# Projections of a path attention in layers across two blocks, diagonals on ScalarE, sines on VectorE

## The edit

ScalarE makes the 44 diagonals, 6 before the first film, 2 behind each of the first eight, and the rest before the ninth; GpSimd makes none. In the path attention VectorE multiplies the sines. The first block keeps the beta projection, six of the eight key halves and the low-rank branch; all eight convolutions come first on VectorE, then the rotations, then the norms, which are taken for two groups at once. All slabs have room of their own and are loaded at once. The last two key halves, the eight query halves and the values move into the second block, behind the matrices of batches 0 to 4, and the query product and the right sides of batch 0 come after them. The last group of beta is copied out raw, and its sigmoid is taken later in SBUF. Probabilities, their transposes and the query products lie in buffers that have become free.

```diff
-            for k in range(KD):
-                for n, l in enumerate(by_pe):
-                    nc.gpsimd.tensor_scalar(taps[:, k, n, :], core.ident[:], kernel[:, k, l:l + 1], None, ALU.mult
-                                            ).then_inc(taps_ready, 1)
...
-            for g in range(16):
+
+            def diagonals(lo, hi):
+                for i in range(lo, hi):
+                    k, n = i // len(by_pe), i % len(by_pe)
+                    l = by_pe[n]
+                    a_.activation(taps[:, k, n, :], core.ident[:], ACT.Copy, scale=kernel[:, k, l:l + 1]
+                                  ).then_inc(taps_ready, 1)
+
+            def films_out(g):
                 j, n = FILM[g // 2], g % 2
                 act.wait_ge(film_ps, g + 1)
                 a_.activation(film[:, j // 2, j % 2, n * 512:(n + 1) * 512], ps[:, 4 + g % 4, :], ACT.Identity,
                               bias=front.film_bias[:, j:j + 1], scale=front.gate[:]).then_inc(film_sb, 1)
+
+            made, each = 6, 2
+            diagonals(0, made)
+            for g in range(8):
+                films_out(g)
+                diagonals(made, made + each)
+                made += each
+            diagonals(made, KD * len(by_pe))
+            for g in range(8, 16):
+                films_out(g)
             ln.deviation(act, 0, 4, 0)
...
-                by = lambda a: a.rearrange("p (b t) -> p b t", b=B)
-                for n in range(G):
-                    pool.wait_ge(s_done, n + 1)
-                    g.tensor_tensor(by(ab[:, n, 1, :]), by(ab[:, n, 1, :]),
-                                    core.filter.rotary[:, 1, :].unsqueeze(1).broadcast_to([P, B, T]), ALU.mult
-                                    ).then_inc(turned, 1)
...
+                def halves(lo, hi):
+                    for i in range(lo, hi):
+                        if i == 0:
+                            pe.wait_ge(slab_loaded[0], 16 * G)
+                        if i == 2 * G:
+                            pe.wait_ge(slab_loaded[1], 16 * 2 * G)
+                        if i >= 2:
+                            pe.wait_ge(p_sb, i - 1)
+                        weights, cols, bank = slab_half(i)
                         for c in range(KD):
+                            mm = nc.tensor.matmul(ps[:, bank, :], weights[:, c, :], xnT[:, c, cols],
+                                                  start=(c == 0), stop=(c == KD - 1))
                         mm.then_inc(p_ps, 1)
...
-                low_products(0, 0)
-                low_products(0, 1)
-                slabs(3)
-                low_products(1, 0)
-                slabs(1)
-                low_products(1, 1)
-                slabs(1)
-                low_products(2, 0)
-                slabs(1)
-                low_products(2, 1)
-                slabs(3)
-                low_products(3, 0)
+                for u in range(3):
+                    low_products(u)
+                halves(0, 2)
+                for u in range(3, UNITS - 1):
+                    low_products(u)
+                    halves(u - 1, u)
+                low_products(UNITS - 1)
+                halves(UNITS - 2, 2 * G)
+                halves(2 * G, 2 * G + 3)
                 norms(0)
-                low_products(3, 1)
-                slabs(2)
+                halves(2 * G + 3, 2 * G + 4)
                 spread_norms(0)
-                slabs(1)
                 norms(1)
-                slabs(2)
                 spread_norms(1)
-                slabs(1)
-                norms(2)
-                slabs(2)
+                halves(2 * G + 4, 2 * G + 5)
                 spread_norms(2)
-                slabs(1)
-                norms(3)
-                slabs(2)
                 spread_norms(3)
-                values()
-                slabs(4)
+                halves(2 * G + 5, EARLY)
...
                 def cosine(g):
                     dve.wait_ge(s_done, g + 1)
                     c.step(v.tensor_tensor(by(w[:, g, :]), by(ab[:, g, 0, :]), wide(core.filter.rotary[:, 0, :]), ALU.mult))
+                    v.tensor_tensor(by(ab[:, g, 1, :]), by(ab[:, g, 1, :]), wide(core.filter.rotary[:, 1, :]), ALU.mult
+                                    ).then_inc(turned, 1)
 
...
-                convolve(0, 0)
-                convolve(0, 1)
-                convolve(1, 0)
-                convolve(1, 1)
-                cosine(0)
-                convolve(2, 0)
-                add_sine(0)
-                convolve(2, 1)
-                cosine(1)
-                invert_norm(0)
-                add_sine(1)
-                convolve(3, 0)
+                for u in range(UNITS):
+                    convolve(u)
+                for g in range(G):
+                    cosine(g)
+                    add_sine(g)
+                    if g == 2:
+                        invert_norms(0)
                 normalise(0)
-                cosine(2)
-                invert_norm(1)
-                add_sine(2)
-                convolve(3, 1)
                 normalise(1)
-                invert_norm(2)
-                cosine(3)
-                add_sine(3)
+                invert_norms(1)
                 normalise(2)
-                invert_norm(3)
                 normalise(3)
...
+                def last_beta():
+                    act.wait_ge(p_sb, 2 * G)
+                    nc.scalar.activation(wb[:, G - 1, :], wb[:, G - 1, :], ACT.Sigmoid, bias=bb[:, G - 1:G]
+                                         ).then_inc(beta_done, 1)
+
+                for u in range(3):
+                    low_out(u)
+                halves_out(0, 2)
+                for u in range(3, UNITS - 1):
+                    low_out(u)
+                    halves_out(u - 1, u)
+                low_out(UNITS - 1)
                 silu(0)
+                halves_out(RAW, 2 * G)
                 silu(1)
+                halves_out(2 * G, 2 * G + 1)
+                silu(2)
+                halves_out(2 * G + 1, 2 * G + 2)
                 square(0)
+                silu(3)
+                square(1)
                 roots(0)
+                halves_out(2 * G + 2, 2 * G + 3)
+                square(2)
+                square(3)
+                halves_out(2 * G + 3, 2 * G + 4)
                 roots(1)
+                last_beta()
+                halves_out(2 * G + 4, EARLY)
...
+                def values():
+                    for b in range(B):
+                        for e in range(2):
+                            for c in range(KD):
+                                mm = mmul(ps[T * e:T * e + T, b // 4, (b % 4) * P:(b % 4 + 1) * P],
+                                          xnT[:, c, b * T:(b + 1) * T], wv[:, c, e, :], start=(c == 0), stop=(c == KD - 1))
+                        if b % 4 == 3:
+                            mm.then_inc(v_ps, 1)
+
                 matrices(0, 0)
                 matrices(1, 4)
                 for b in (2, 3, 4):
                     pe.wait_ge(mt_sb, G * (b - 1))
                     matrices(b, XB(b))
-                pe.wait_ge(mt_sb, G * 4)
+                pe.wait_ge(mt_sb, G * 5)
+                halves(EARLY, MIDDLE)
+                values()
+                halves(MIDDLE, HALVES)
+                pe.wait_ge(p_sb, HALVES)
                 queries(0, YB(0))
-                pe.wait_ge(mt_sb, G * 5)
+                pe.wait_ge(v_sb, 4)
                 right_sides(0, XB(0))
...
-                right_out(0, XB(0))
+
+                def halves_out(lo, hi):
+                    for i in range(lo, hi):
+                        act.wait_ge(p_ps, i + 1)
+                        _, cols, bank = slab_half(i)
+                        a.activation(SLABS[i // (2 * G)][1][:, i // 2 % G, cols], ps[:, bank, :], ACT.Copy).then_inc(p_sb, 1)
+
+                def values_out(lo, hi):
+                    for n in range(lo, hi):
+                        act.wait_ge(v_ps, n + 1)
+                        a.activation(v2[:, 4 * n:4 * n + 4, :].rearrange("p b c -> p (b c)"), ps[:, n, :], ACT.Copy
+                                     ).then_inc(v_sb, 1)
+
+                halves_out(EARLY, MIDDLE)
+                values_out(0, 1)
                 turn_inverses(0)
+                values_out(1, 3)
                 act.wait_ge(zeroed, 2)
                 act.wait_ge(v_stored[0], 4 * 16)
                 for h in range(8):
...
                     at = (S * h + T) % P
                     act.dma_start(invT[at:at + S, 0].rearrange("p g j c -> p (g j) c")[:, :, cols],
                                   invT_dram[0, rows, :].rearrange("m (t c) -> t m c", t=S)).then_inc(inv_loaded[0], 16)
+                values_out(3, 4)
+                halves_out(MIDDLE, HALVES)
+                right_out(0, XB(0))
...
-                for g in range(G):
-                    masked_q(0, g, YB(0))
+
...
+                for g in range(G):
+                    masked_q(0, g, YB(0))
```

(100 more changed lines are left out.)

113 lines of the change are left out of this document (32 added, 81 removed).

## The computation

```python
# stage 4, cut: x is normalised and modulated, K is the filter of the state space model
x = x * (1.0 + mod_gate * scale_in) + mod_gate * shift_in
y = irfft(rfft(x, n=2 * L) * rfft(K, n=2 * L))[:L] + x * D_skip      # a causal convolution per channel
y = y * (1.0 + mod_gate * scale_out) + mod_gate * shift_out
...
# stage 5, cut: hs is the normalised x
q, k, v = hs @ q_w.T, hs @ k_w.T, hs @ v_w.T
w_raw = hs @ w1.T @ w2.T
w_raw = silu(sum(pad(w_raw)[:, i:i + t] * conv_w[:, i] for i in range(3)))
Ah, Bh = w_raw.reshape(b, t, 16, 4, 16)[..., 0::2, :], w_raw.reshape(b, t, 16, 4, 16)[..., 1::2, :]
Wdir = Ah * cos(theta) + Bh * sin(theta)
Wdir = Wdir * rsqrt(sum(Wdir * Wdir, -1) + 1e-06)
beta = sigmoid(hs @ bt_w.T + bt_b) * 2.0
Mw = where(strict, (wh @ wh.T) * beta, 0);  rhs = where(strict, (wh @ kh.T) * beta, 0)
Bmat = solve_triangular(Mw + eye, rhs, lower=True)
logits = (qh @ kh.T - where(incl, qh @ wh.T, 0) @ Bmat) * SCALE
o = softmax(where(incl, logits, -1e30)) @ vh
return o @ o_w.T
```

## Baseline

| what | value |
|---|---|
| time, median of three | 2489.64 us |
| profiled execution: time, span | 2498.39 us, 2496.2 us |
| busy shares of PE, DVE, ACT, POOL | 89%, 57%, 39%, 23% |
| mean granted TensorE clock | 0.934 |
| the 44 diagonals on GpSimd | 1727.01 to 1771.5 us, median 1054 ns each |
| VectorE's last lag ends; TensorE's last filter matmul ends | 1800.5; 1797.4 us |
| films 0 to 7 on ScalarE | one of 0.78 us every 1.72 us |
| path attention, first block | 1877.9 to 1973.3 us |
| its sines on GpSimd | 4, median 2357 ns, from 1905.2 to 1940.6 us |
| its SiLU on ScalarE | 4, median 2002 ns |
| path attention, second block: start; batch 0 starts | 1973.3; 2014.1 us |

### Its profile

How to read it: one execution, slowest core, us unless ns; L and a number is a source line. 1 busy time by engine, 2 the same in 40 slices (tenths; PEclk the granted TensorE clock), 3 DMA queues, 4 the chain that set the end, 5 groups by cost and what they waited for, 6 DMA issues and landing times. The chain is left out here.

```text
span 2496.2 us, 61525 instructions
## 1 busy us (share of the span) xinstructions
PE 2224.3 (89%) x26428; PEld 1493.7 (60%) x26428; DVE 1420.9 (57%) x2527; ACT 980.6 (39%) x1545; POOL 576.9 (23%) x591
## 2 busy tenths in 40 slices
PE   7999999999999897998988888888898768989899
PEld 3555555555555554555555555555563468888787
DVE  4344433333333244445899999995946567776522
ACT  3444444444443421111655555553136224444321
POOL 1039700000000000000133232325304336565100
PEclk9999999999999886999999999998998879999899
DMA  3211111111110000111322222221001122222132
GB/s 95 55 28 29 28 30 53 28 28 28 55 29 2 27 0 13 32 38 41 95 83 81 74 81 78 80 81 40 1 1 36 26 44 47 36 48 28 69 124 95
DMA packets 137692, 117.91 MB, mean 47 GB/s; under 512 B 110438, under 2 KB 121978, under 8 KB 132731
## 3 DMA queue, kind: packets, MB, share of 16 engines
q1 hardware_dynamic: 133114, 114.23, 16.8%
q10 hardware_dynamic: 4352, 0.26, 0.1%
HBM read 107.11 MB, written 7.34 MB: 46 GB/s over the span
## 5 line engine op out<-in xcount | busy, mean ns | idle before, releaser
L676 DVE TENSOR_REDUCE xa_part_max<-psum 128x2 f32<-128x802 f32 (+1 forms) x256 | 241.9, 987 | 493.4 <-PE psum L423 493.3
L577 ACT ACTIVATE xa_probT<-psum,zero_column 128x1024 f32<-128x1024 f32 (+1 forms) x224 | 223.6, 1049 | 308.1 <-PE psum L441 308.0
L1396 POOL TENSOR_TENSOR tk_exp_all<-tk_exp_all,tk_exp_left 128x577 f32<-128x577 f32 x64 | 120.9, 1889 | 361.6 <-ACT tk_exp_left L1567 361.6
L1620 DVE MAX8 tk_top<-tk_left 128x8 f32<-128x1601 f32 x96 | 175.1, 1824 | 4.1
L1622 DVE MATCH_REPLACE8 tk_left<-tk_top,tk_left 128x1601 f32<-128x1601 f32 x96 | 173.9, 1811 | 0.0
L1486 PE MATMUL psum<-tk_ctx,tk_attnT 128*128 128x192 f32 (+1 forms) x832 | 145.9, 333 | 16.5 <-ACT tk_attnT L1573 15.7
L1466 PE MATMUL psum<-tk_ctxT,tk_qwt 97*128 97x512 f32 (+1 forms) x256 | 128.4, 585 | 34.7 <-ACT tk_ctxT L1529 34.7
L1486 PEld LDWEIGHTS psum<-tk_ctx,tk_attnT 128*128 128x128 f32 (+1 forms) x832 | 136.8, 192 | 23.8 <-ACT tk_attnT L1573 21.5
L434 PE MATMUL psum<-xa_qbd,xa_kT 32*128 32x128 f32 (+1 forms) x3328 | 124.0, 283 | 22.8 <-DVE xa_part_max L676 18.9
L464 PEld LDWEIGHTS psum<-xa_probT,xa_v 128*32 128x32 f32 x6656 | 98.8, 110 | 62.8 <-issue 62.2
L434 PEld LDWEIGHTS psum<-xa_qbd,xa_kT 32*128 32x128 f32 (+1 forms) x3328 | 103.8, 182 | 49.2 <-issue 28.3
(11 more groups left out here) (487 smaller groups left out, 4296.6 us busy)
## 6 DMA issues: line engine op xcount, KB each, us to landing
tk_ctx<-in_ctx SPq DMA_DIRECT2D x16, 1248.0 KB, 5.4
tk_ctxT<-in_ctxT SPq DMA_DIRECT2D x16, 1200.8 KB
ec_w<-in_ec_w SPq DMA_DIRECT2D x16, 1024.0 KB, 6.8
xa_ctx<-in_ctxT SPq DMA_DIRECT2D x16, 800.5 KB, 5.1
xa_ctx<-in_ctxT SPq DMA_DIRECT2D x32, 400.2 KB, 7.2
m_gate_up<-in_m_gate_up SPq DMA_DIRECT2D x17, 256.0 KB, 2.6
m_down<-in_m_down SPq DMA_DIRECT2D x17, 128.0 KB, 2.5
ff_w<-in_ff_w SPq DMA_DIRECT2D x2, 1024.0 KB, 5.6
```

The lines of the kernel that those rows point to most:

```text
L577: a_.activation(probT[0:w, par, u, :, 0:n], ps[0:w, at:at + 2, 0:n], ACT.Exp, bias=core.zero[0:w, :]).then_inc(e_done, 1)
L676: v.tensor_reduce(part_max[:, n, m, 2 * u:2 * u + 2], ps[:, bank[u]:bank[u] + 2, 0:z - a], AX.X, ALU.max, negate=True).then_inc(max_step, 1)
L1620: c.step(nc.vector.max(best, src))
```

## Expected

VectorE's chain was taken to bound the first block once TensorE's work moved out. First block -27, second block's delay +2, convolution -2 gave -27 us: 2463 us, range 2454 to 2474.

## On the chip

New time over old: 0.9908, so faster.

The changed kernel takes 2470.49 us as the median of seven runs (2457.07 to 2479.24), against 2493.12 us for seven of the kernel before (2487.05 to 2499.01). The ratio is 0.9908, with a 95% interval from 0.9882 to 0.9934: 16 to 29 us less, 22.6 by the medians, which is 0.9%. The profiled execution took 2466.28 us, with a span of 2464.6.

The account below looks back on a forecast made before the run.

Parts of the forecast that it names:

- The forecast of 27 us for the first block: Path attention's first block: VectorE's chain of 48 us from 1891.3 plus some 7 us waiting ends near 1946, not 1973.
- the hole: Second block, TensorE doing 0.40 us of work in 28 while VectorE inverts; ten halves and all values, about 24 us, move there.
- The sines: First block: sines add 4.9 us to VectorE, but the GpSimd overlap that stretched a cosine to 3.03 us is gone.
- The opening of the second block: ScalarE empties the last pieces behind eight DMA issues, query product and right sides follow: 2 us of delay.
- Twice the time for the moved work, the strongest way to a slower kernel: Second block: lower clock adds 24 us to moved halves; if first block saves only 15, 2499 us; slower 0.04.
- The convolution: Filtered cross-attention: without GpSimd's 44 products sharing time, some 27 VectorE lags save 70 ns each, 2 us.
- the two small terms: 2 us of delay in the second block's opening and 2 us saved in the filtered cross-attention's convolution.

## Afterwards

### Why the time fell, and where the forecast was right or wrong

**The main cause.** TensorE and VectorE both had idle time in the path attention's first block, since their work was ordered so that each ran on alone for a while. The change did two things. It moved ten projection halves and all values, 24 us of TensorE's work, to a place in the second block where TensorE had been busy for 0.40 of 28 us, waiting for small inverses on VectorE and for transfers; and it put the remaining work into layers, all convolutions, then all rotations, then the norms of two groups at once, with few changes of ScalarE's tables and the sines on VectorE. The block went from 94.5 to 70.4 us. With the move alone it took 79.8 us, with the new order alone 86.0: 14.7 and 8.5 us, 23.2 of the 24.1. In an execution with the better clock (65.9 us, one projection half ordered otherwise) both together gave 28.6. Each kernel has one execution and their clocks differ (0.82 with the move alone, 0.94 with the order alone, 0.86 and 0.92 with both), so it is shown that each part helps and neither is enough, but not whether their gains only add up. The move makes the opening of the second block 1.8 us longer, the diagonals on ScalarE save 1.0, and the whole from the filter stage to the end is 22.8 us shorter, by the medians of seven runs 22.6.

**The forecast of 27 us for the first block** was a sum of VectorE's work (48 us) and 7 us of waits from the first convolution on. From the first convolution to the last instruction it measured 55.8 us in the profiled execution against these 55, with VectorE busy for 46.7 and idle for 9.1. With the clock up it was 53.3, with 46.7 and 6.6. So the sum held. The block gave 24.1 us and not 27 because this execution ran slower on TensorE. Its low-rank products took 5.97 us, where they took 4.5 to 4.6 in the other kernels with a changed first block, and started 0.6 us later behind a load. With the diagonals alone changed, and the block as before, they took 5.99 us in the one execution, so the new block is not what slowed them. The first convolution thus began 15.2 us into the block; the forecast took 13.3, as before, and the other four kernels with the new order had 13.1 to 13.3. The lower clock came again at the block's end, where 16 small matmuls took 5.41 us instead of 3.72. In an execution that differed only in where one half stands, and that was granted 0.92 in this block instead of 0.86, the block took 65.9 us, 28.6 less than before: the forecast lies between the two.

**That the hole was the reason** was half right. The forecast told the gain as that of the move and priced the chain that was left in its new order without saying that the old order could not have reached it. With the move alone the block stays 9.4 us longer than with both; up to 3.5 us of that are the lower clock of that execution, an estimate from 16 matmuls that took 7.4 us there and 3.9 before.

**The tables were not seen.** The kernel before loads activation tables ten times in the block, the new order four times, at 1.28 us each. Six loads put back between the SiLUs, with three one-column square roots, made VectorE wait 8.9 us more, as long as they keep ScalarE (8.6 us). That is the same number of loads as the order took away; how much of its share of the gain they are in the old order, where other waits cover some of them, is not separated. The Trainium skill, page "ScalarE: Activation LUTs", section "What ACT_TABLE_LOAD costs", states 1283 ns for a load, and the traces agree with 1.28 us. The same section adds a drain of about 1380 ns to every switch; no such time appears here, where a load started at 1923.21 us, the square root at 1924.50, the next load at 1924.80 and the SiLU at 1926.10.

**The sines.** The forecast said 4.9 us more of VectorE's work against a crossing that had cost one stretched cosine, and took no net gain. With the sines put back on GpSimd and TensorE's clock alike, the time from the first cosine to the block's end grew by some 3.8 us: three of VectorE's instructions beside them took 3.3 us instead of 1.2. So the sines on VectorE are part of the gain, which the forecast did not see. By the Trainium skill, page "SBUF — State Buffer", section "SBUF: two separate sides", a VectorE instruction that reads two tensors of SBUF and a GpSimd instruction that reads SBUF take turns on one pair of ports, held for a whole instruction. The trace agrees: in the kernel before a sine ran on GpSimd from 1914.00 to 1916.35 us, and the cosine that VectorE issued at 1914.40 ended at 1917.43, 1.1 us after the sine, where it takes 1.2 alone.

**The opening of the second block**: 2 us of delay forecast, 1.8 measured, and for the reason given: ScalarE's eight DMA issues hold back the last halves until 1978 us, and the query product follows. TensorE itself ended the moved work only at 1977.4 us, 38 us into the block, so that the issues account for a part of the delay that is not separated. Twice the time for the moved work, the strongest way to a slower kernel, did not come: TensorE was granted 0.57 in the 11 us ahead of the moved work, but 0.90 and 0.99 from 1950.7 us on, where it was busy without a break for the first 18 us.

**The convolution**: 2 us forecast, and VectorE's lags do end 2.1 us earlier, with 1216 instead of 1270 ns for a lag of 960 columns. The stage is only 1.0 us shorter, and by the diagonals alone as well. The other microsecond went into the 64 matmuls of the feed-forward behind it, 642 instead of 624 ns each at a clock granted at 0.92 instead of 0.93, 640 to 642 in every execution with the diagonals on ScalarE, and 624 in the one of the kernel before; why is open. With the diagonals alone changed, the time from the filter stage to the end was 769.9 us against 769.2 before.

**The total** came out 7.5 us above the forecast of 2463, inside its range. Some 3.5 us of that is the start of the reckoning: the forecast set out from 2489.64 us, and seven runs of the kernel before have a median of 2493.12. The rest is the gain, 22.6 us instead of 27, of which the first block lacks 2.9 and the convolution 1.0. That the total stayed in the range is no test of the two small terms: the seven runs of the changed kernel alone spread over 22 us.

### What to carry to other kernels

When two engines are each half idle in a block, look for a later stretch in which one of them has nothing to do, and ask of every piece of work who needs its result first: what nothing needs yet can go there. Then order what stays in layers, so that one engine's chain is not cut by another's tables, ports or small exchanges; here each gave part of the block's gain by itself (14.7 and 8.5 of 24.1 us), and neither all of it. Judge such a change by stretches of the trace when the same code elsewhere moves by more than the effect.

### What the runs showed of the hardware

The linear attention, a stage ahead of all that was changed, whose code is the same in all eight kernels, took 118.7, 119.8, 128.7 to 128.9 or 137.2 us, and so decided more of the total than any single part of the change. Its last stretch in the kernels before, after, and with the moved work in the old order (start and end, length, busy us of PE, PEld, DVE, ACT and POOL with counts, granted clock, DMA share, GB/s):

```profile
947.00:986.00 39.00, 28.02 (x76) 16.09 (x74) 14.07 (x28) 1.54 (x3) 0.00 (x0) 0.54 0.00 0
```

```profile
948.00:976.80 28.80, 17.57 (x70) 10.23 (x70) 13.94 (x28) 0.89 (x2) 0.00 (x0) 0.73 0.00 0
```

```profile
950.00:997.00 47.00, 34.79 (x92) 18.63 (x90) 19.80 (x41) 6.47 (x12) 0.00 (x0) 0.61 0.00 0
```

VectorE's 14 us of work are the same in the first two, while TensorE's takes 28 us at a granted clock of 0.54 and 17.6 at 0.73. In the third the clock is 0.61 over 47 us and had already been 0.66 from 890 us on, where the other two were granted 0.96 to 0.98 until 917. TensorE was busy for 27 to 29 of every 30 us from 890 to 947 us in all three, and the clock fell all the same; why it fell sooner in one execution than in another is open. This is most of why the kernel with the moved work alone, 12.7 us shorter than before from the filter stage on, took 2496.59 us in its one execution: ahead of the filter stage it was 11.1 us longer, 8.5 of them in the linear attention.
